# Feature-map attention of one layer: values and state as stationary column groups, scores round the row groups, all chunks in one pipeline

## The chip, the cores and the metric

One core of a Trainium2 chip runs the whole program. The metric is the device time of one execution in microseconds (us). The kernel before took 7748.44 us in the median of three runs (7725.37 to 7758.1).

The engines are TensorE (PE; its loads of the stationary operand are shown apart, as PEld), VectorE (DVE), ScalarE (ACT), GpSimd (POOL) and SyncE (SP, which issues the DMAs). Each works through its own list of instructions in order; they meet at semaphores.

## The reference, cut to what matters

The program is four layers of attention and feed-forward, each followed by a layer norm, over 4 sequences of 1024 tokens of 128 numbers. The change touches the attention of the fourth layer alone:

```python
B, N, D, H = 4, 1024, 128, 8           # as the kernel runs it; DK = DV = 16, DF = 32
def _hedgehog(x, w, b):
    y = einsum('bhnd,ed->bhne', x, w) + b
    return concatenate([exp(y), exp(-y)], axis=-1)     # 32 features a head
q, k = _hedgehog(q, fmq_w, fmq_b), _hedgehog(k, fmk_w, fmk_b)
def step(S, inp):                       # causal linear attention, chunk by chunk
    qi, ki, vi = inp
    attn = where(mask, einsum('bhcd,bhed->bhce', qi, ki), 0.0)
    intra = einsum('bhce,bhev->bhcv', attn, vi)
    inter = einsum('bhcd,bhdv->bhcv', qi, S)
    S = S + einsum('bhcd,bhcv->bhdv', ki, vi)
    return (S, intra + inter)
# then RMS norm over the 16 values of a head (weight rms_w), times Wo, plus x
```

## The kernel before, in words

`transformer` runs the stages one after another, each a function with a block of five instruction lists. Only `hedgehog` (L1728) is touched, and two constants that it loads. The stage starts when SP issues its 11 loads (L1778) and ends with the last sum into `x_tok` (L1972); the layer norm after it starts with L107.

The stage walks over 8 chunks of 512 tokens (2 of each sequence, `n` = 0 and 1), each of 4 tiles of 128 tokens. The 8 heads are 2 groups of 4; a group's features lie as 4 x 32 = 128 partitions. Per chunk:

- `features` (L1835): four 128x512 products of the weights and the tokens into the four banks `p_a`; ScalarE takes the exponential into `feat` (L1812).
- `values` (L1844, L1846): the values of a tile (128 columns) and the two turned key features into `p_m`; VectorE copies all 384 columns into `vf` (L1937).
- `scores` (L1859): for two tiles at once, keys by queries of each head, 32 rows of the array each, the eight products of a head in a row; VectorE masks the four banks into `attn` (L1943).
- `mix` (L1874, L1877): features times `state` with 64 columns, and for each head the masked scores as the stationary operand with 16 columns of values moving, into `p_o`; tokens lie on the partitions. ScalarE copies `p_o` into `o` (L1818). Then the state product `p_s` (L1882); TensorE waits for its own product and counts `s_tile`. VectorE masks it by head and adds it to `state` (L1950, L1953).
- norm: POOL squares `o` (L1792), VectorE sums (L1959) and scales (L1962), POOL takes the root by a power (L1794), VectorE multiplies (L1964).
- `tail`: TensorE turns the result (L1894), ScalarE copies it into `oT` (L1803), TensorE projects (L1898), VectorE adds it to `x_tok` (L1972).

The order of each engine's list is written by hand, inside a loop over the 4 sequences. The first chunk's `norm(0)` stands in VectorE's list behind `values(1, 0)` and ahead of the first masks of the second chunk; its `tail(0)` follows the second tile of the second chunk. `norm(1)`, `tail(1)` and `result(1)` stand at the end of each sequence, ahead of the next one's features.

Of the kernel before, what the change touches and what calls it, by code (L numbers as in the profile page):

```python
# [10 lines left out]
ALU = mybir.AluOpType  # L11
# [1716 lines left out]
def hedgehog(nc, g):  # L1728
    HEADS, DV, GROUPS, HG = 8, 16, 2, 4
    DF = 2 * DV  # L1730
    GV = HG * DV
    SCALE = DF ** -0.5
    with Phase(nc, "hh") as ph:
# [3 lines left out]
        wvT = ph.sb("wvT", [P, D])  # L1737
# [8 lines left out]
        vf = ph.sb("vf", [P, 2, D + GROUPS * P])  # L1746
        attn = ph.sb("attn", [P, 2, HG, 2 * GROUPS, P])
        state = ph.sb("state", [P, GROUPS, GV])
        update = ph.sb("update", [P, GROUPS, GV])
        o = ph.sb("o", [P, 2, CH])  # L1750
# [7 lines left out]
        p_m = ph.ps("m", [P, D + GROUPS * P])  # L1758
        p_o = ph.ps("o", [P, D])
# [4 lines left out]
        s_m, s_vf, s_tile = ph.sem("m"), ph.sem("vf"), ph.two("tile")  # L1764
        s_att, s_mask = ([ph.sem(f"{n}{h}") for h in range(HG)] for n in ("att", "mask"))
        s_o, s_oc, s_sraw, s_upd, s_state = (ph.sem(n) for n in ("o", "oc", "sraw", "upd", "state"))
        s_sq, s_pow, s_var, s_rstd, s_on, s_ot, s_otc, s_y, s_res = (
            ph.sem(n) for n in ("sq", "pow", "var", "rstd", "on", "ot", "otc", "y", "res"))
        STEPS = TB + 1
        with nc.Block() as block:  # L1770
# [10 lines left out]
            @block.gpsimd  # L1781
            def _(pool):
                with pool.Fori(0, BATCH) as b:
                    for n in range(2):
                        c = b * 2 + n

                        pool.wait_ge(s_tile[n], b * 4)
                        pool.tensor_copy(xs[:, n, :], g.xT[:, bass.ds(c * CH, CH)]).then_inc(s_xs, 1)
                    for n in range(2):
                        c = b * 2 + n  # L1790
                        pool.wait_ge(s_oc, c * 4 + 4)
                        pool.tensor_tensor(osq[:, n], o[:, n], o[:, n], ALU.mult).then_inc(s_sq, 1)  # L1792
                        pool.wait_ge(s_var, c + 1)
                        pool.tensor_tensor(rstd[:, n], var[:, n], g.minus_half[:, 0:CH // DV], ALU.pow).then_inc(s_rstd, 1)  # L1794

            @block.scalar
            def _(act):
                act.wait_ge(s_bias, 2)
                with act.Fori(0, BATCH) as b:
                    def tail(n):  # L1800
                        c = b * 2 + n
                        act.wait_ge(s_ot, c + 1)
                        act.activation(oT[:, n], p_y[:], ACT.Copy).then_inc(s_otc, 1)  # L1803

                    for n in range(2):
                        c = b * 2 + n

                        act.wait_ge(s_tile[n], b * 4)
                        for f in range(2 * GROUPS):
                            act.wait_ge(s_feat, c * 4 + (f + 1))  # L1810
                            kind = f // GROUPS
                            act.activation(feat[:, n, f, :], p_a[f][:], ACT.Exp, bias=bias[:, kind:kind + 1],  # L1812
                                           scale=sign[:, 0:1]).then_inc(s_exp, 1)
                        act.wait_ge(s_sq, c)
                        act.wait_ge(s_on, c)
                        for i in range(4):
                            act.wait_ge(s_o, c * 4 + (i + 1))
                            act.activation(o[:, n, i * D:(i + 1) * D], p_o[:], ACT.Copy, scale=SCALE).then_inc(s_oc, 1)  # L1818
                            if n == 1 and i == 1:
                                tail(0)  # L1820
                    tail(1)

            @block.tensor
            def _(pe):
                pe.wait_ge(s_in, 176)
                for k in range(2):
                    pe.matmul(p_a[k][:, 0:GROUPS * P], wqk[:, k], feature_w[:, k], start=True, stop=True).then_inc(s_w, 1)
                pe.wait_ge(s_wc, 3)
                with pe.Fori(0, BATCH) as b:
                    def features(n):  # L1830
                        c = b * 2 + n
                        for f in range(2 * GROUPS):
                            pe.wait_ge(s_mask[f], c * 2)
                            kind, group = f // GROUPS, f % GROUPS
                            pe.matmul(p_a[f][:], w[:, kind, group * P:(group + 1) * P], g.xT[:, bass.ds(c * CH, CH)],  # L1835
                                      start=True, stop=True).then_inc(s_feat, 1)

                    def values(n, i):
                        t = b * TB + (4 * n + i)
                        pe.wait_ge(s_vf, t)  # L1840
                        if i == 0:
                            pe.wait_ge(s_xs, b * 2 + (n + 1))
                            pe.wait_ge(s_exp, b * 8 + (4 * n + 4))
                        pe.matmul(p_m[:, 0:D], xs[:, n, i * P:(i + 1) * P], wvT[:], start=True, stop=True)  # L1844
                        for group in range(GROUPS):
                            mm = pe.transpose(p_m[:, D + group * P:D + (group + 1) * P],  # L1846
                                              feat[:, n, GROUPS + group, i * P:(i + 1) * P], g.ident[:])
                        mm.then_inc(s_m, 1)

                    def scores(n, pair):  # L1850
                        for h in range(HG):

                            pe.wait_ge(s_mask[h], b * 4 + (2 * n + pair))
                            rows = slice(DF * h, DF * h + DF)
                            for u in range(2):
                                cols = slice((2 * pair + u) * P, (2 * pair + u + 1) * P)
                                for group in range(GROUPS):
                                    at = (u * GROUPS + group) * P
                                    mm = pe.matmul(p_a[h][:, at:at + P], feat[rows, n, GROUPS + group, cols],  # L1859
                                                   feat[rows, n, group, cols], start=True, stop=True)  # L1860
                            mm.then_inc(s_att[h], 1)

                    def mix(n, i):
                        t = b * TB + (4 * n + i)
                        pair, u = i // 2, i % 2
                        pe.wait_ge(s_vf, t + 1)
                        pe.wait_ge(s_state, b * STEPS + (4 * n + i + 1))
                        if u == 0:
                            for h in range(HG):
                                pe.wait_ge(s_mask[h], b * 4 + (2 * n + pair + 1))  # L1870
                        pe.wait_ge(s_oc, t)
                        for group in range(GROUPS):
                            out = p_o[:, group * GV:(group + 1) * GV]
                            pe.matmul(out, feat[:, n, group, i * P:(i + 1) * P], state[:, group, :], start=True, stop=False)  # L1874
                            for h in range(HG):
                                col = group * GV + h * DV
# [1169 lines left out]
```

## Time and profile before

| | |
|---|---|
| median of three runs (lowest, highest) | 7748.44 us (7725.37, 7758.1) |
| the profiled execution's own time | 7728.69 us |
| its span | 7726.9 us |
| TensorE busy in the span | 6234.7 us (81%) |
| VectorE, ScalarE, GpSimd busy | 4905.8, 3502.5, 3068.1 us |
| mean granted TensorE clock | 0.899 of full speed |

The profile is one execution on the chip. A row of the timeline gives the start in us, the time until the last of a run of like instructions ends, the engine, the line in the kernel, what it writes and reads, and how many there were; in brackets stands how long the engine had been idle and what released it. [...] An f32 matmul leaves two records, an f32 transpose one; a burst's length has the duration of its last record in it. A shape such as 128*32 128x64 means 128 rows by 32 columns of the array, and an operand of 128 partitions by 64 columns moving through.

### The profile page before, as it was taken

The numbers are of one execution on the slowest core, as the hardware profiler recorded it, in microseconds if no ns is written. First come the engines' busy times: TensorE is split into PE (matmuls) and PEld (weight loads), VectorE is DVE, ScalarE is ACT, GpSimd is POOL, SyncE is SP. The second block draws the span as 40 slices with busy tenths as digits, with TensorE's granted clock in tenths as the row PEclk, the third lists the DMA queues.
The fourth block names the chain that finished last, engine by engine and source line by source line (L and its number), as shares of the span: only waits on it lengthen the run. The fifth ranks groups of instructions, "written<-read, shape, count | busy, mean of one in ns | idle before, by whom it ended". The sixth has DMA issues, their size and how long they took to land. (4 is left out here: it accounts for less than half of the span.)

```text
span 7726.9 us, 223077 instructions
## 1 busy us (share of the span) xinstructions
PE 6234.7 (81%) x85066; PEld 4219.1 (55%) x85066; DVE 4905.8 (63%) x8518; ACT 3502.5 (45%) x5692; POOL 3068.1 (40%) x1935
## 2 busy tenths in 40 slices
PE   7999998638978777758877887788688878877885
PEld 4666665415756555645554555455455545554553
DVE  4888885362134542238875786687578768866885
ACT  4888885213334431014543553455345435534552
POOL 0000000000010001127865784687378648846882
PEclk8999998769988975569999999999899999999998
DMA  4000000000000000012222222222222222222222
GB/s 134 18 18 19 19 19 19 5 0 22 0 8 2 2 2 4 0 42 65 67 67 56 65 67 64 59 67 66 57 65 68 59 64 67 68 64 59 68 66 56
DMA packets 383157, 335.36 MB, mean 43 GB/s; under 512 B 175655, under 2 KB 270026, under 8 KB 381642
## 3 DMA queue, kind: packets, MB, share of 16 engines
q1 hardware_dynamic: 382794, 330.30, 17.0%
q8 instruction: 255, 4.18, 0.2%
q14 instruction: 108, 0.88, 0.0%
HBM read 79.16 MB, written 50.34 MB: 17 GB/s over the span
## 5 line engine op out<-in xcount | busy, mean ns | idle before, releaser
L2251 PE MATMUL loc_p_w<-layer_wqkv,loc_sT 128*128 128x512 f32 x2304 | 1203.3, 632 | 14.5 <-DVE loc_part L2378 13.6
L2575 POOL TENSOR_TENSOR loc_rnorm<-loc_floor,minus_half 128x16 f32<-128x16 f32 x384 | 1117.5, 2910 | 222.0 <-DVE loc_floor L2391 198.6
L2567 POOL TENSOR_TENSOR loc_rot<-loc_rot,loc_part 128x512 f32<-128x512 f32 x768 | 975.2, 1282 | 464.8 <-DVE loc_part L2378 463.4
L2376 DVE TENSOR_TENSOR loc_rot<-loc_p_w,layer_table 128x512 f32<-128x512 f32 x768 | 527.5, 687 | 626.0 <-ACT loc_square L2480 573.8
L496 DVE CUSTOM_DVE_ANT_0 att_biased<-att_p_s,time_bias 128x1024 f32<-128x1024 f32 x512 | 625.6, 1222 | 175.8 <-PE att_p_s L428 99.2
L546 ACT ACTIVATE att_probs<-att_biased,att_least 128x1024 f32<-128x1024 f32 x512 | 590.7, 1154 | 179.9 <-DVE att_least L496 170.5
L2480 ACT ACTIVATE loc_square<-loc_p_w 128x512 f32<-128x512 f32 x768 | 460.1, 599 | 453.4 <-PE loc_p_w L2251 453.4
L437 PE MATMUL att_p_t<-ident,att_probs 128*128 128x128 f32 x4096 | 564.6, 275 | 26.8 <-DVE att_pT L504 14.7
L437 PEld LDWEIGHTS att_p_t<-ident,att_probs 128*128 128x128 f32 x4096 | 468.8, 141 | 168.9 <-issue 59.4
L2251 PEld LDWEIGHTS loc_p_w<-layer_wqkv,loc_sT 128*128 128x128 f32 x2304 | 376.0, 197 | 277.3 <-ACT loc_v L2488 121.5
L2378 DVE TENSOR_TENSOR loc_part<-loc_p_w,layer_table 128x512 f32<-128x512 f32 x768 | 523.1, 681 | 0.0
L2257 PE MATMUL loc_p_x<-ident,loc_probs 128*128 128x128 f32 x1536 | 215.5, 285 | 355.8 <-ACT loc_probs L2496 353.0
L2582 POOL TENSOR_TENSOR loc_qn<-loc_rot,loc_rnorm 128x1024 f32<-128x1024 f32 x192 | 483.1, 2516 | 35.0 <-POOL loc_rnorm L2575 31.0
L2385 DVE TENSOR_REDUCE loc_power<-loc_square 128x8 f32<-128x512 f32 x768 | 477.7, 664 | 0.0
L583 POOL COPY att_v<-v_all 128x64 f32 (+1 forms) x64 | 15.1, 237 | 1124.7 <-PE att_p_o L449 1124.7
L2318 PEld LDWEIGHTS loc_p_x<-layer_wo,loc_oT 128*128 128x128 f32 x3072 | 368.1, 196 | 151.6 <-ACT loc_oT L2468 149.4
L2488 ACT ACTIVATE loc_v<-loc_p_w 128x512 f32<-128x512 f32 x384 | 229.5, 598 | 468.5 <-PE loc_p_w L2251 468.5
L2468 ACT ACTIVATE loc_oT<-loc_p_x 128x512 f32<-128x512 f32 x384 | 209.3, 595 | 471.2 <-PE loc_p_x L2257 471.2
L2257 PEld LDWEIGHTS loc_p_x<-ident,loc_probs 128*128 128x128 f32 x1536 | 169.4, 143 | 462.8 <-issue 362.1
L2318 PE MATMUL loc_p_x<-layer_wo,loc_oT 128*128 128x128 f32 x3072 | 403.1, 286 | 9.5 <-ACT loc_oT L2468 9.5
L504 DVE COPY att_pT<-att_p_t 128x512 f32<-128x512 f32 x512 | 351.1, 686 | 2.7 <-PE att_p_t L437 2.7
L2304 PE MATMUL loc_p_o<-loc_vw,loc_pT 64*32 64x64 f32 x24576 | 310.8, 225 | 46.8 <-issue 41.8
(409 smaller groups left out, 12533.3 us busy)
## 6 DMA issues: line engine op xcount, KB each, us to landing
loc_vw<-loc_v SPq DMA_DIRECT2D x3060, 64.0 KB, 2.0
loc_slot<-mirror SPq DMA_DIRECT2D x384, 32.0 KB
mirror<-x_tok SPq DMA_DIRECT2D x192, 64.0 KB
gff_slot<-mirror SPq DMA_DIRECT2D x96, 128.0 KB, 2.4
mirror<-x_tok SPq DMA_DIRECT2D x48, 256.0 KB, 2.3
layer_wqkv<-in_L_ffn_Wqkv SPq DMA_DIRECT2D x7, 1536.0 KB, 8.0
q_terms<-prj_parts SPq DMA_DIRECT2D x24, 384.0 KB, 3.2
att_q<-q_terms SPq DMA_DIRECT2D x64, 144.0 KB
```

What stands on the lines that cost most here:

```text
L437: mm = pe.transpose(p_t[n][:, j * P:(j + 1) * P], probs[:, t % 2, kt * P:(kt + 1) * P], g.ident[:])
L496: dve.tensor_tensor_reduce(biased[:, t % 2, :], p_s[t % 2][:], g.time_bias[:, TB - 1 - t:TB - 1 - t + SEQ], 1.0, -NEG, ALU.add, ALU.min, l ...
L546: act.activation(probs[:, t % 2, :], biased[:, t % 2, :], ACT.Exp, bias=least[:, t % 2:t % 2 + 1], scale=-1.0)\
L2251: pe.matmul(p_w[n % 2][:], sT[:, s, :], wqkv[:, m * CH:(m + 1) * CH], start=True, stop=True).then_inc(s_w, 1)
L2318: mm = pe.matmul(p_x[0][:, 0:D], oT[:, pair, :], wo[:, pair, :], start=(pair == 0), stop=(pair == PAIRS - 1))
L2376: dve.tensor_tensor(rot[:, m], x, cos.to_broadcast([P, HH, LOCAL_DH]), ALU.mult)
L2378: dve.tensor_tensor(part[:, m].rearrange("p h (a d) -> p h a d", a=2), swapped, sin.rearrange("p b (a d) -> p b a d", a=2).to_broadcast([P ...
L2385: dve.tensor_reduce(power[:, m * HH:(m + 1) * HH], square[:, m], AX.X, ALU.add).then_inc(s_red, 1)
L2480: act.activation(square[:, ORDER[n]].rearrange("p h d -> p (h d)"), p_w[n % 2][:], ACT.Square)\
L2567: pool.tensor_tensor(rot[:, m], rot[:, m], part[:, m], ALU.add).then_inc(s_add, 1)
L2575: pool.tensor_tensor(rnorm[:, half], floor_[:, half], g.minus_half[:, 0:LOCAL_HEADS], ALU.pow).then_inc(s_pow, 1)
L2582: pool.tensor_tensor(qn[:], rot[:, 0:2].rearrange("p a h d -> p (a h) d"), across(rnorm[:, 0:LOCAL_HEADS], LOCAL_DH), ALU.mult).then_inc(s ...
```

## The change

What it does:

- `mix` swaps the roles. The state and the values become the stationary operands, 32 columns a head (16 values and 16 zeros), each head in its own column group; features and masked scores move through with 128 columns. `p_o` then holds values on the partitions and tokens along the columns. ScalarE copies it into `mixed`, TensorE turns it back into `p_o` (`turn_back`), and ScalarE copies the 16 true columns of each head into `o`. For this the values are padded from 128 to 256 columns (`wvT`, `vf`, `p_m`, `state`, `update`, `p_s` grow with them).
- `scores` goes round the four row groups instead of head by head.
- The loop over sequences becomes one pipeline over the 8 chunks: the features of chunk c+1 are made in chunk c, norm and output of chunk c-1 run in chunk c. The first and last two chunks are written out, the loop covers the middle.
- The self-wait and `s_tile` go.

The diff, cut (the waits of ScalarE and POOL are left out; the calls show their order):

```diff
-    GV = HG * DV
+    GV = HG * DF
+    ALLV = GROUPS * GV
...
+        def chunks(eng, prologue, body, ending):
+            prologue()
+            for n in range(2):
+                body(0, n, True)
+            with eng.Fori(0, BATCH - 2) as it:
+                for n in range(2):
+                    body(it + 1, n, True)
+            for n in range(2):
+                body(BATCH - 1, n, n == 0)
+            ending(2 * BATCH - 1, 1)
...
             def _(pool):
+                def body(b, n, more):
+                    c = b * 2 + n
+                    if more and not first(c):
+                        copy_x(c + 1, 1 - n)
+                    if not first(c):
+                        squares(c - 1, 1 - n)
+                        roots(c - 1, 1 - n)
...
             def _(act):
+                def keep_mixed(c, i):
+                    act.wait_ge(s_o, c * 4 + (i + 1))
+                    act.activation(mixed[:], p_o[:], ACT.Copy, scale=SCALE).then_inc(s_mixed, 1)
+                def keep_turned(c, n, i):
+                    act.wait_ge(s_tb, c * 4 + (i + 1))
...
+                    act.activation(o[:, n, i * D:(i + 1) * D].rearrange("p (a v) -> p a v", v=DV),
+                                   p_o[:].rearrange("p (a v) -> p a v", v=DF)[:, :, 0:DV], ACT.Copy).then_inc(s_oc, 1)
...
+                def body(b, n, more):
+                    c = b * 2 + n
+                    if not first(c):
+                        keep_turned(c - 1, 1 - n, 3)
+                    for i in range(2):
+                        keep_mixed(c, i)
+                        keep_turned(c, n, i)
+                    keep_mixed(c, 2)
+                    if not first(c):
+                        keep_normed(c - 1, 1 - n)
+                    keep_turned(c, n, 2)
+                    if more:
+                        features(c + 1, 1 - n)
+                    keep_mixed(c, 3)
...
             def _(pe):
-                        pe.matmul(p_m[:, 0:D], xs[:, n, i * P:(i + 1) * P], wvT[:], start=True, stop=True)
+                    pe.matmul(p_m[:, 0:ALLV], xs[:, n, i * P:(i + 1) * P], wvT[:], start=True, stop=True)
...
+                    for u in range(2):
+                        cols = slice((2 * pair + u) * P, (2 * pair + u + 1) * P)
                         for group in range(GROUPS):
+                            at = (u * GROUPS + group) * P
+                            for h in range(HG):
+                                rows = slice(DF * h, DF * h + DF)
+                                mm = pe.matmul(p_a[h][:, at:at + P], feat[rows, n, GROUPS + group, cols],
+                                               feat[rows, n, group, cols], start=True, stop=True)
...
-                            pe.matmul(out, feat[:, n, group, i * P:(i + 1) * P], state[:, group, :], start=True, stop=False)
-                            for h in range(HG):
-                                col = group * GV + h * DV
-                                mm = pe.matmul(p_o[:, col:col + DV], attn[:, pair, h, u * GROUPS + group, :],
-                                               vf[:, i % 2, col:col + DV], start=False, stop=(h == HG - 1))
...
+                        for h in range(HG):
+                            pe.matmul(p_o[h * DF:(h + 1) * DF, tokens], state[:, group, h * DF:(h + 1) * DF],
+                                      feat[:, n, group, i * P:(i + 1) * P], start=True, stop=False)
+                        for h in range(HG):
+                            col = group * GV + h * DF
+                            mm = pe.matmul(p_o[h * DF:(h + 1) * DF, tokens], vf[:, i % 2, col:col + DF],
+                                           attn[:, pair, h, u * GROUPS + group, :], start=False, stop=True)
...
-                        pe.wait_ge(s_sraw, t + 1)
-                        pe.sem_inc(s_tile[n], 1)
...
+                def turn_back(c, i):
+                    pe.wait_ge(s_mixed, c * 4 + (i + 1))
+                    for group in range(GROUPS):
+                        tokens = slice(group * P, (group + 1) * P)
+                        mm = pe.transpose(p_o[:, tokens], mixed[:, tokens], g.ident[:])
+                    mm.then_inc(s_tb, 1)
...
+                def body(b, n, more):
+                    c = b * 2 + n
+                    values(c, n, 0)
+                    scores(c, n, 0)
+                    values(c, n, 1)
+                    if not first(c):
+                        turn_back(c - 1, 3)
+                    mix(b, n, 0)
+                    values(c, n, 2)
+                    turn_back(c, 0)
+                    mix(b, n, 1)
+                    scores(c, n, 1)
+                    turn_back(c, 1)
+                    values(c, n, 3)
+                    mix(b, n, 2)
+                    if not first(c):
+                        turn_normed(c - 1, 1 - n)
+                    turn_back(c, 2)
+                    if more:
+                        features(c + 1)
+                    if not first(c):
+                        out_project(c - 1, 1 - n)
+                    mix(b, n, 3)
...
             def _(dve):
+                def body(b, n, more):
+                    c = b * 2 + n
...
+                    values(c, n, 0)
+                    mask(c, 0)
+                    values(c, n, 1)
+                    if not first(c):
+                        powers(c - 1, 1 - n)
+                    update_state(b, n, 0)
+                    values(c, n, 2)
+                    update_state(b, n, 1)
+                    mask(c, 1)
+                    values(c, n, 3)
+                    if not first(c):
+                        normalise(c - 1, 1 - n)
+                    update_state(b, n, 2)
+                    if not first(c):
+                        result(c - 1)
+                    update_state(b, n, 3)
...
-    c["c_own_head"] = (q // 32 == np.arange(64)[None] // 16).astype(f32)
+    c["c_own_head"] = (q // 32 == k // 32).astype(f32)
...
+    a["L3_attn_WvT"] = np.pad(i["L3_attn_Wv"].T.reshape(D, 8, 16), [(0, 0), (0, 0), (0, 16)]).reshape(D, 256)
```

## Rows read from the trace of the kernel before

**Rows 1.** Stretches: length; PE, PEld, DVE, ACT, POOL busy (instructions); granted clock; DMA share, GB/s.

```profile
2971.28:2987.57 16.29, 7.97 (x12) 3.43 (x13) 1.40 (x5) 3.11 (x4) 1.16 (x2) 0.57 0.15 39
2987.57:3193.05 205.48, 161.92 (x784) 139.73 (x785) 48.58 (x98) 19.25 (x36) 29.02 (x12) 0.58 0.00 0
...
3377.16:3390.47 13.31, 3.74 (x15) 2.85 (x14) 2.83 (x6) 0.60 (x1) 6.47 (x2) 0.50 0.00 0
sum 419.19, PE 324.22 PEld 278.15 DVE 98.03 ACT 38.51 POOL 57.62; mean PE 81.06 PEld 69.54 DVE 24.51 ACT 9.63 POOL 14.40
```

**Rows 2.** Waits of TensorE, 2987.57 to 3377.16: total us, times, longest.

```profile
PE hh_p_o L1874 <- DVE hh_attn L1943: 29.5, 8, 6.9
PE hh_p_y L1894 <- DVE hh_on L1964: 25.2, 3, 8.4
```

**Rows 3.** Timeline of the norm in one sequence, and at a sequence's end.

```profile
3030.88 5.43 POOL L1794 TENSOR_TENSOR hh_rstd<-hh_var,minus_half 128x32 f32<-128x32 f32 x1 [8.70 <-DVE hh_var L1962]
...
3036.34 0.69 DVE L1964 TENSOR_TENSOR hh_on<-hh_o,hh_rstd 128x512 f32<-128x512 f32 x1 [5.54 <-POOL hh_rstd L1794]
3036.95 2.48 DVE L1943 TENSOR_TENSOR hh_attn<-hh_p_a,hh_causal 128x512 f32<-128x512 f32 x4
...
3039.68 0.66 PE L1874 MATMUL hh_p_o<-hh_state,hh_feat 128*128 128x64 f32 x2 [6.90 <-DVE hh_attn L1943]
...
3183.44 1.12 PE L1894 MATMUL hh_p_y<-ident,hh_on 128*128 128x128 f32 x4 [8.41 <-DVE hh_on L1964]
```

**Rows 4.** Timeline of TensorE's bursts, at either clock.

```profile
3131.11 2.82 PE L1859 MATMUL hh_p_a<-hh_feat 32*128 32x128 f32 x32
...
3157.47 5.13 PE L1859 MATMUL hh_p_a<-hh_feat 32*128 32x128 f32 x32
...
3191.16 0.19 PEld L1835 LDWEIGHTS hh_p_a<-xT,hh_w 128*128 128x128 f32 x1 [0.24 <-issue]
...
3196.23 0.27 PE L1859 MATMUL hh_p_a<-hh_feat 32*128 32x128 f32 x1
...
3197.86 1.02 PE L1877 MATMUL hh_p_o<-hh_vf,hh_attn 128*128 128x16 f32 x8
...
3202.14 1.83 PE L1877 MATMUL hh_p_o<-hh_vf,hh_attn 128*128 128x16 f32 x8
```

**Rows 5.** Groups of the stage: busy us, mean ns of one, idle before.

```profile
L1943 DVE TENSOR_TENSOR hh_attn<-hh_p_a,hh_causal 128x512 f32<-128x512 f32 x64 | 42.0, 687 | 20.7 <-PE hh_p_a L1859 20.7
...
L1812 ACT ACTIVATE hh_feat<-hh_p_a,hh_bias,hh_sign 128x512 f32<-128x512 f32 x32 | 24.9, 777 | 46.0 <-PE hh_p_a L1835 45.1
...
L1937 DVE COPY hh_vf<-hh_p_m 128x384 f32<-128x384 f32 x32 | 17.8, 555 | 63.7 <-PE hh_p_m L1846 63.7
...
L1950 DVE TENSOR_TENSOR hh_update<-hh_p_s,hh_own_head 128x128 f32<-128x128 f32 x32 | 9.3, 292 | 151.3 <-PE hh_p_s L1882 151.3
...
L1818 ACT ACTIVATE hh_o<-hh_p_o 128x128 f32<-128x128 f32 x32 | 8.9, 277 | 283.4 <-PE hh_p_o L1877 283.4
...
L1803 ACT ACTIVATE hh_oT<-hh_p_y 128x512 f32<-128x512 f32 x8 | 4.8, 597 | 48.6 <-PE hh_p_y L1894 48.6
...
L1924 DVE COPY hh_w<-hh_p_a 128x256 f32<-128x256 f32 x2 | 0.8, 424 | 1.2 <-PE hh_p_a L1827 1.2
```

**Rows 6.** Timeline of TensorE in the multilevel stage: its mix, first and last burst.

```profile
2413.69 0.32 PE L1444 MATMUL mla_p_o<-mla_pT,mla_vx 128*32 128x64 f32 x8 [0.47 <-DVE x_tok L1686]
...
2415.36 0.32 PE L1446 MATMUL mla_p_o<-mla_pT,mla_vw 128*32 128x64 f32 x8
2415.62 0.71 PE L1395 MATMUL mla_p_x<-mla_wv,mla_xs 128*128 128x128 f32 x4
```

**Rows 7.** Granted clock by stretch: after features, then on, and the multilevel stage.

```profile
3026.20:3034.00 7.80, 5.71 (x44) 3.94 (x42) 1.33 (x3) 2.03 (x3) 3.12 (x1) 0.94 0.00 0
3034.00:3080.00 46.00, 31.52 (x148) 29.78 (x148) 11.33 (x23) 1.71 (x5) 8.33 (x3) 0.50 0.00 0
...
2318.04:2897.50 579.46, 453.27 (x7874) 326.59 (x7873) 283.49 (x606) 246.57 (x412) 30.32 (x95) 0.85 0.01 2
```

More of the change, by code:

```diff
@@ L1782, in _, with copy_x @@
             def _(pool):
[L1783 to L1794, printed above, removed]
+                def copy_x(c, n):
+                    if not early(c):
+                        pool.wait_ge(s_m, c * 4 - 4)
+                    pool.tensor_copy(xs[:, n, :], g.xT[:, bass.ds(c * CH, CH)]).then_inc(s_xs, 1)
@@ L1799, in _, with features @@
[L1799 to L1821, printed above, removed]
+                def features(c, n):
+                    if not early(c):
+                        act.wait_ge(s_sraw, c * 4 - 4)
+                    for f in range(2 * GROUPS):
+                        act.wait_ge(s_feat, c * 4 + (f + 1))
+                        kind = f // GROUPS
+                        act.activation(feat[:, n, f, :], p_a[f][:], ACT.Exp, bias=bias[:, kind:kind + 1],
+                                       scale=sign[:, 0:1]).then_inc(s_exp, 1)
@@ new lines, in features, with values @@
+                def features(c):
+                    for f in range(2 * GROUPS):
+                        if not first(c):
+                            pe.wait_ge(s_mask[f], c * 2)
+                        kind, group = f // GROUPS, f % GROUPS
+                        pe.matmul(p_a[f][:], w[:, kind, group * P:(group + 1) * P], g.xT[:, bass.ds(c * CH, CH)],
+                                  start=True, stop=True).then_inc(s_feat, 1)
+                def values(c, n, i):
+                    t = c * 4 + i
+                    if not first(t):
+                        pe.wait_ge(s_vf, t)
+                    if i == 0:
+                        pe.wait_ge(s_xs, c + 1)
+                        pe.wait_ge(s_exp, c * 4 + 4)
+                    pe.matmul(p_m[:, 0:ALLV], xs[:, n, i * P:(i + 1) * P], wvT[:], start=True, stop=True)
+                    for group in range(GROUPS):
+                        mm = pe.transpose(p_m[:, ALLV + group * P:ALLV + (group + 1) * P],
+                                          feat[:, n, GROUPS + group, i * P:(i + 1) * P], g.ident[:])
+                    mm.then_inc(s_m, 1)
@@ new lines, in out_project, with prologue @@
+                def out_project(c, n):
+                    pe.wait_ge(s_otc, c + 1)
+                    for i in range(4):
+                        mm = pe.matmul(p_y[:, i * D:(i + 1) * D], oT[:, n, i * P:(i + 1) * P], woT[:],
+                                       start=True, stop=True)
+                    mm.then_inc(s_y, 1)
+                def prologue():
+                    pe.wait_ge(s_in, 176)
+                    for k in range(2):
+                        pe.matmul(p_a[k][:, 0:GROUPS * P], wqk[:, k], feature_w[:, k], start=True, stop=True).then_inc(s_w, 1)
+                    pe.wait_ge(s_wc, 3)
+                    features(0)
@@ new lines, in values, with mask @@
+                def values(c, n, i):
+                    t = c * 4 + i
+                    dve.wait_ge(s_m, t + 1)
+                    if not (isinstance(t, int) and t < 2):
+                        dve.wait_ge(s_sraw, t - 1)
+                    dve.tensor_copy(vf[:, i % 2], p_m[:]).then_inc(s_vf, 1)
+                def mask(c, pair):
+                    for h in range(HG):
+                        dve.wait_ge(s_att[h], c * 2 + (pair + 1))
+                        dve.tensor_tensor(attn[:, pair, h], p_a[h][:].rearrange("p (a q) -> p a q", q=P),
+                                          causal[:].unsqueeze(1).to_broadcast([P, 2 * GROUPS, P]), ALU.mult)\
+                           .then_inc(s_mask[h], 1)
@@ L1993, with ending @@
+                def ending(c, n):
+                    powers(c, n)
+                    normalise(c, n)
+                    result(c)
+                chunks(dve, prologue, body, ending)
 DEPTH, LOCAL_HEADS, LOCAL_DH, WINDOW = 6, 16, 64, 32
```

256 lines of the change are left out of this document (114 added, 142 removed).

## The prediction, on record before the result

> **What bounds the kernel now.** I read the time in stretches first, because only one stage of many is touched. The stage `hedgehog` takes 419.2 us of the 7726.9 us span [rows 1]; nothing outside it is edited, so the change can win at most that. [...]
>
> The waits come next. In the steady part TensorE's matmuls stand 29.5 us for the masked scores (8 times) and 25.2 us for the normalised output [rows 2]. The timeline shows one cause for both: POOL's root (L1794) takes 5.43 us, VectorE sits 5.54 us for it inside `norm`, the four masks stand behind it in VectorE's order, and TensorE stands 6.90 us behind the masks [rows 3]. At the end of each batch the same root is waited for directly, 8.41 us [rows 3]. Eight chunks, four of each sort.
>
> Last the durations of TensorE's own groups. At 2.4 GHz a 512-column f32 record takes 0.43 us (its load 0.19, after 0.24 idle behind the load before [rows 4]); so 256 columns are 0.213 us and 128 columns 0.107 us (an f32 matmul is two records, a transpose one). The `mix` matmuls move only 16 columns, yet eight of them take 1.02 us at the high and 1.83 us at the low clock [rows 4], that is 0.107 and 0.22 us a record: the price is the 128-column stationary operand, not the data. The scores, eight records per row group in turn, take 2.82 and 5.13 us a pair of tiles [rows 4].
>
> **The change, part by part**, at 2.4 GHz unless said; one chunk of four tiles, along TensorE's order in `body`.
>
> *Mix.* 20 records with 128 stationary columns become 32 records with 32 stationary columns and 128 moving ones, four column groups beside each other. The trace has this very form in the multilevel stage, with 64 moving columns: 16 groups of eight records start 0.111 us apart [rows 6], which is 2 x 64 columns per group: all four column groups run at once. So with 128 columns I take 2 x 0.213 x 2 head groups = 0.85 us a tile. Bounds: 0.85, and 32 x 0.107 = 3.4 us if nothing overlaps. I take the first, since that row is the same form. Leaving the 32-column form costs 0.15 us (2415.36 + 0.11 to 2415.62 [rows 6]); I charge 0.15 at each entry to scores and mix except where a wait precedes it, and at each exit from mix.
>
> *Scores.* The same 32 records, now round the row groups: eight per row group, 8 x 0.107 = 0.85 us if four run at once; bounds 0.85 and today's 2.6 (2.82 less the last one's end). In today's order neighbouring heads already overlap: 32 x 0.107 would be 3.4. I take 0.85. The last record ends 0.16 us after its place (0.27 long, [rows 4]).
>
> *Values, state.* The values matmul moves 256 columns: 2 x 0.213 + 2 transposes 0.21 = 0.64 us. The state product is 4 x 0.107 = 0.43 us as before, its data now as wide as its weights. VectorE pays: the copy from PSUM grows from 384 to 512 columns, 0.56 to 0.69 us (mask L1943 is that size), update and add from 0.29 to 0.42 us each (L1924 is 256 columns) [rows 5]; per chunk 4 x (0.69 + 0.84) + 8 x 0.69 + about 2.2 for norm and result (three operations of 512 columns, one small) = 13.8 us, under TensorE's time, so it counts only where TensorE waits.
>
> *Added.* Per tile a ScalarE copy of 256 columns (between 0.28 and 0.60 [rows 5], 0.39 by columns), two transposes (0.21), a second ScalarE copy (0.28, strided; bound 0.28 to 0.39). There is one `p_o`, so `mix` of the next tile waits for that copy. ScalarE sums to some 6.5 us a chunk.
>
> *Moved.* Norm and output of chunk c-1 run inside chunk c. VectorE starts `powers` about 5 us into the chunk, after the first masks; the root ends at about 11.3 us; `normalise` stands behind the second masks at about 13 us. So the 5.43 us are hidden, with 1.7 us to spare; behind a late root would stand the update of tile 2 and with it mix of tile 3. The x copy is ahead of the squares on POOL and waits for nothing late. The self-wait after each state product goes; I count nothing for it. ScalarE's `keep_normed` waits for TensorE's turn; behind it stands the copy for which mix of tile 3 waits, and the features' 3.4 us lie between. SP issues the same 11 loads; two of them double, 96 KB more. The stage's first stretch moves 39 GB/s [rows 1], so at most 2.5 us; at least nothing, since the loads run side by side and the number of issues stays. I take nothing.
>
> *Sum of a chunk.* Values 0.64. Scores 0.15 + 0.85 + 0.16 = 1.16. Four masks 2.48 and 0.25 until TensorE starts (3036.95 + 2.48 to 3039.68 [rows 3]): 2.73; the next values and a turn back hide in it. Mix of tile 0 until mix of tile 1: mix 0.85, exit 0.15, state 0.43, values 0.64, turn back 0.21 + 0.16, ScalarE 0.04 + 0.28, start 0.20 = 2.96; the 0.39 us copy hides behind state and values. Mix 1, exit, state, entry, scores: 0.85 + 0.15 + 0.43 + 0.15 + 0.85 + 0.16 = 2.59. Masks again 2.73. Mix 2 and state 1.43. Turn normed 0.43, turn back 0.21, features 8 x 0.43 = 3.44, projection 0.85: 4.93; the exponentials (0.78 us each, L1812 [rows 5]) run under projection and mix. Mix 3 and state with entry and exit 1.58. Together **20.75 us** at 2.4 GHz. At 1.2 GHz the TensorE terms (14.8 us) double: **35.5 us**.
>
> *The clock.* It is what I can price least. Today it rises after the features and falls while `mix` loads weights for 16 columns, or in the wait for the root: 0.94 in 3026 to 3034, 0.50 from there to 3080 [rows 7]. Both go: `mix` moves full columns, and the longest wait left is for masks, 2.7 us less some 0.9 of work in it. The multilevel stage has the same kind of mix between its own waits, and a granted clock of 0.85 [rows 7], that is 2.4 GHz for 0.70 of the time. With that, a chunk is 1 / (0.70/20.75 + 0.30/35.5) = 23.7 us.
>
> *Stage.* 16.3 us until the first values as now [rows 1], 8 x 23.7 = 189.6, less norm and output missing in the first chunk and features in the last (4.7, at this clock 5.5), plus the last turn back 0.6, plus squares to result at the end, 13.3 as now [rows 1]: 214 us. Saved: 419.2 - 214 = 205 us. The profiled execution took 7728.7 us, so 7523 by it; it lies near the low end of the three runs (7725.4 to 7758.1), and I set the forecast against their median 7748.4: **7543 us**.
>
> [...]
>
> **The rivals.** (a) *The low clock stays.* If the mask waits, twice a chunk, drop the clock each time, the chunk goes to 35.5 us: 16.3 + 284 - 9 + 14 = 305 us, 114 saved, **7634**. For it: today's stage is at 0.58. Against: the features alone raise it each time, and the two causes of falling go. (b) *The single `p_o` becomes the bound.* If for the other three tiles, too, copy, turn back and second copy lie bare (0.39 + 0.16 + 0.21 + 0.16 + 0.28 + 0.30 = 1.5 us), a chunk is 25.2 us at the high clock and near 40 at the low, and with half the time at each 30.9: 16.3 + 247 - 6 + 14 = 271 us, **7600**. Against: state, values, scores or features stand between in TensorE's order. (c) *The groups don't overlap, and the kernel gets slower.* Then the 192 records per chunk of mix and scores take 0.213 us each at 1.2 GHz instead of 0.053, and the clock has no cause to rise (today's row groups in turn ran 5.1 us at the low level without raising it [rows 4]): 35.5 + 30.7 = 66.2 us a chunk, 551 us, 132 more, **7880**. It decides from a chunk of 49.7 us, 0.127 us a record. Against it are [rows 6]. (d) *The norm isn't hidden after all*: a root later than `normalise` by 3 us adds 24 us, 7567, inside the range.
>
> **How the numbers follow.** The forecast, with (d), has 0.70, (a) 0.13, (b) 0.12, (c) 0.05. With the high clock throughout: 16.3 + 166 - 4.7 + 13.9 = 191.5 us, 228 saved, 7520, and with the spread of the runs (23 below the median) about 7495: the low end. Scores at today's price add 8 x 2 x 1.8 = 28 us, 7571; (b) 7600: the high end is 7605. Outside stay (a) and (c). Within 0.5% (39 us, about what a measurement of this kernel can tell from no change) lies only the edge of (c), a chunk between 45 and 54 us: 0.02; slower 0.04; faster 0.94.
>
> **What would show it.** Eight records of mix within 0.22 us at the high clock; 32 score records within 1.1 us; the wait for `hh_on` gone from TensorE's list; a granted clock near 0.85 in the stage and chunks 21 to 26 us apart; the mask wait as the longest one left, about 1.9 us. I am wrong if column groups of 128 columns start one by one, if the clock stays near 0.55, if ScalarE's copies head TensorE's waits, or if time moves outside the stage.

## The result, and the profile after

The changed kernel took 7523.22 us in the median of four runs (7514.95 to 7527.44), the kernel before beside it 7742.34 us in four (7725.37 to 7758.1): 0.9716 of the time, 95% interval [0.9701, 0.9731]. The forecast was 7543 us, the range 7495 to 7605. The profiled execution took 7524.32 us with a span of 7522.5 us.

First the time by stretches: the first loads up to the first values, the pipeline, the end, and below them two chunks of the pipeline. Columns are those of [rows 1].

```profile
2961.43:2977.41 15.98, 7.78 (x12) 3.44 (x13) 1.53 (x5) 3.11 (x4) 1.16 (x2) 0.58 0.17 46
2977.41:3152.99 175.58, 142.00 (x1996) 106.59 (x1996) 102.10 (x191) 46.30 (x99) 48.92 (x20) 0.97 0.01 1
3152.99:3166.01 13.02, 3.19 (x12) 2.49 (x12) 2.48 (x5) 0.60 (x1) 6.55 (x2) 0.61 0.00 0
sum 204.58, PE 152.97 PEld 112.52 DVE 106.11 ACT 50.00 POOL 56.63; mean PE 50.99 PEld 37.51 DVE 35.37 ACT 16.67 POOL 18.88
...
3020.90:3044.46 23.56, 19.21 (x255) 14.51 (x253) 13.18 (x25) 6.24 (x13) 7.07 (x3) 0.93 0.01 2
3044.46:3065.95 21.49, 17.68 (x254) 13.23 (x253) 12.93 (x24) 6.24 (x13) 7.08 (x3) 1.00 0.01 2
```

The stage went from 419.19 [rows 1] to 204.58 us, 214.6 less. TensorE's busy time halved, from 324.22 to 152.97 us, although it now runs more matmuls; the granted clock of its steady part went from 0.58 to 0.97. One chunk at the full clock takes 21.49 us; one in which the clock fell for a while takes 23.56. It fell in three of the eight, the first one (0.92, and without a norm 21.9 us long), the third and the seventh (0.93). The sums of the other engines changed by less than 12 us each. The rest of the program, of which nothing is edited, took 7307.7 us in the profile before (7726.9 less 419.2) and 7317.9 after. Over all profiled executions of this study it lay between 7290.6 and 7331.9 us. So the stage's own length tells more of this change than the whole time does, and the experiments are read by it: each is one profile, and where a kernel was profiled twice its stage came out within 0.1 us (the changed kernel) and 1.8 us (e7).

Next TensorE's waits in the pipeline (total us, times, longest):

```profile
PE hh_p_o L1944 <- DVE hh_attn L2029: 26.5, 16, 1.8
PE hh_p_o L1944 <- ACT hh_o L1858: 3.7, 8, 0.5
PE hh_p_m L1909 <- DVE hh_vf L2024: 2.2, 3, 1.0
```

The 8.4 us waits for the normalised output inside the pipeline [rows 2] are gone (one is left, 8.8 us, at the stage's end), and the waits for masks are 1.8 us at most instead of 6.9. Last the timeline of one chunk, the rows that carry its sum:

```profile
3044.46 0.60 PE L1909 MATMUL hh_p_m<-hh_wvT,hh_xs 128*128 128x256 f32 x2
...
3045.20 1.17 PE L1925 MATMUL hh_p_a<-hh_feat 32*128 32x128 f32 x32
...
3046.39 2.48 DVE L2029 TENSOR_TENSOR hh_attn<-hh_p_a,hh_causal 128x512 f32<-128x512 f32 x4
...
3049.13 0.43 PE L1944 MATMUL hh_p_o<-hh_feat,hh_state 128*32 128x128 f32 x8 [1.47 <-DVE hh_attn L2029]
3049.35 0.43 PE L1948 MATMUL hh_p_o<-hh_attn,hh_vf 128*32 128x128 f32 x8
...
3050.14 0.71 PE L1953 MATMUL hh_p_s<-hh_vf 128*128 128x128 f32 x4
...
3050.36 5.43 POOL L1818 TENSOR_TENSOR hh_rstd<-hh_var,minus_half 128x32 f32<-128x32 f32 x1 [1.27 <-DVE hh_var L2047]
...
3052.18 0.43 PE L1944 MATMUL hh_p_o<-hh_feat,hh_state 128*32 128x128 f32 x8 [0.46 <-ACT hh_o L1858]
...
3057.76 0.43 PE L1944 MATMUL hh_p_o<-hh_feat,hh_state 128*32 128x128 f32 x8 [1.73 <-DVE hh_attn L2029]
3058.03 0.68 DVE L2053 TENSOR_TENSOR hh_on<-hh_o,hh_rstd 128x512 f32<-128x512 f32 x1
```

Eight records of `mix` start 0.22 us before the next eight (3049.13, 3049.35), 27 ns a record; 32 score records end 1.17 us after they began, a little over the 1.1 forecast. POOL's root runs from 3050.36 to 3055.79, under `mix` of the first two tiles and the second scores, and `normalise` begins at 3058.03, behind the second masks. Two readings of [rows 4] hold here, too. The kernel issues 16 score products a pair of tiles, and the row has 32 records; the four transposes of a chunk's `turn_normed` leave four (L1969). And the eight `mix` records are given 0.43 us though the next eight start after 0.22: the length has the last record's own duration in it.

### The profile page after: what moved, and what is told of

It reads as the page before. It is cut to its first block and busy times, and to the rows that moved or that the text cites. A ratio compares the mean times of both kernels' runs of the same rounds, so it can differ in the third digit from the quotient of the medians.

```text
span 7522.5 us, 223906 instructions
## 1 busy us (share of the span) xinstructions
PE 6083.1 (81%) x85514; PEld 4069.2 (54%) x85514; DVE 4899.4 (65%) x8518; ACT 3517.6 (47%) x5724; POOL 3068.4 (41%) x1935
```

## Experiments

**Theories.** (1) Two causes had held the clock down, the 16-column `mix` and the waits for the root, and only taking away both brings the gain. (2) The pipeline alone is the gain. (3) The new form of `mix` alone is. All lengths below are those of the stage in a profiled execution, with its mean granted clock; the changed kernel stands at 204.6 us and 0.92, and at 204.7 and 0.92 in a second profile.

| | order before | pipeline |
|---|---|---|
| old `mix`, scores round | e4: 409.1 us, 0.60 | e2: 278.0 us, 0.76 |
| new `mix`, scores round | e3: 294.0 us, 0.83 | changed kernel: 204.6 us, 0.92 |

The stages of e4 and e3 (e2's and the changed kernel's stand further down and above):

```profile
2961.54:3370.62 409.08, 285.03 (x1572) 239.77 (x1572) 95.02 (x200) 38.55 (x72) 57.65 (x24) 0.60 0.01 2
```

```profile
2958.80:3252.81 294.01, 171.15 (x2020) 121.63 (x2020) 108.36 (x200) 50.84 (x104) 58.52 (x24) 0.83 0.01 3
```

### The scores' order: e1 and e4

```diff
-for u: for group: for h:      # e1: scores of the changed kernel head by head
+for h: for u: for group:
```

> The changed kernel with the scores of a head in a row again, as before the change. The length compared is that of the stage, from the first load to the last sum into x_tok: 419.2 us before, 204.6 us changed. If the round order is worth what the prediction charged for it (1.8 us a pair of tiles at the high clock, 16 pairs), the stage takes about 233 us. If the masks are what is waited for, the order is worth nothing: in both kernels the first mask starts 1.19 us after the first score at the high clock and the four take 2.48 us, and the products that TensorE has left fit under them; then 202 to 208 us.

```profile
2964.16:3165.74 201.58, 174.14 (x2020) 135.19 (x2020) 107.57 (x200) 50.01 (x104) 56.66 (x24) 0.94 0.02 5
...
3054.21 2.82 PE L1925 MATMUL hh_p_a<-hh_feat 32*128 32x128 f32 x32
...
3055.40 2.49 DVE L2028 TENSOR_TENSOR hh_attn<-hh_p_a,hh_causal 128x512 f32<-128x512 f32 x4 [0.20 <-PE hh_p_a L1925]
...
PE hh_p_o L1943 <- DVE hh_attn L2028: 1.6, 3, 0.9
```

Above are e1's stage, the start of a pair and what is left of TensorE's waits for masks. The scores take 2.82 us instead of 1.17, and the stage is 3 us shorter, 0.4 us below the second outcome's range. The first mask starts 1.19 us after the first score (3055.40 less 3054.21), just as in the changed kernel (3046.39 less 3045.20), because the first head is done by then; the three other heads are made while VectorE masks, which takes 2.48 us in any case. The time only moves from the wait for masks (26.5 us to 1.6) into matmuls, and with TensorE at work instead of waiting the clock stayed at 1.00 in the steady part, where the changed kernel fell to 0.92 or 0.93 in three chunks of eight. That is where the 3 us come from: at the full clock e1's chunks are no shorter (21.9 us against 21.5). In the old kernel (e4, the same edit the other way round):

> The kernel before with one part of the change alone: scores round the row groups. By the rows at face value (5.1 us a pair of tiles at the low clock down to 1.7, 16 pairs) the stage falls from 419.2 to about 365 us. If the masks bound it, only the pairs at the low clock gain, about 1 us each since the masks then start one after another at 0.61 instead of 1.02 us: 400 to 415 us.

It gave 409.1 us at 0.60, 10 us less than before and inside the second outcome's range. So going round the row groups is worth nothing in the pipeline, and little outside it.

### One part without the other: e2 and e3

```diff
+pe.matmul(p_o[:, group*GV:(group+1)*GV], feat[...], state[:, group, :], ...)   # e2
+pe.matmul(p_o[:, col:col+DF], attn[...], vf[:, i%2, col:col+DF], ...)          # for each head
-keep_mixed, turn_back
```

> The changed kernel, pipeline and all, but mix in the old form: masked scores and features stationary with 128 columns, values moving (32 columns, since the padding stays), tokens on the partitions, no turn back and one ScalarE copy a tile. Theory 1, both parts are needed, because narrow moving data keep the clock low: granted clock 0.55 to 0.7 and a stage of 320 to 360 us. Theory 2, the pipeline alone pays, because the wait for the root was what let the clock fall: clock above 0.85; mix 2.1 instead of 0.85 us a tile at the high clock, less the turn back, so 215 to 235 us.

```diff
+features(c); pair 0; [masks of pair 0 behind norm(c-1) if n == 1]; mix 0, 1; tail(c-1)   # e3
+pair 1; mix 2, 3; if n == 1: norm, turn and projection of c
```

> The changed kernel's mix, scores and turn back, but norm, output and features in the order of the kernel before: each chunk's features at its start, the first chunk's norm ahead of the second one's masks, the second one's norm and output at the end of the sequence. Theory 1, both parts are needed: about 7 + 13 us of waiting for the root a sequence come back, 80 us, and some of the clock: 290 to 330 us, clock 0.7 to 0.85. Theory 3, the form of mix alone pays: below 240 us.

The waits of e3, in the steady part:

```profile
PE hh_p_o L1940 <- DVE hh_attn L2022: 56.2, 16, 8.6
PE hh_p_y L1965 <- DVE hh_on L2046: 27.5, 3, 9.3
```

Against e4, the new `mix` alone takes away 115 us, the pipeline alone 131, both 204. e3 lies in the range that theory 1 gave it, e2 (278.0 us) in none, below theory 1's and above theory 2's: none of the three theories holds as stated. Each part gains most of its worth alone, and they share some 42 us. A small part of these may be the self-wait, which is gone in e2 and e3 alike and was not taken away by itself: TensorE stood 6.8 us for its own `p_s` in e4's stage. The padding is in both, too. In e3 the waits for the root are there as in [rows 2], 8.6 and 9.3 us at the longest, and the clock is 0.83 all the same; in e2 they are gone and it is 0.76.

### What in the old mix costs: e8, e10, e5

e8 is e2 with the masked scores multiplying all 128 columns of a group's values instead of a head's 32: the same weight loads in the same number, only wider data.

```diff
-pe.matmul(p_o[:, col:col+DF], attn[...], vf[:, i%2, col:col+DF], ...)
+pe.matmul(p_o[:, group*GV:(group+1)*GV], attn[...], vf[:, i%2, group*GV:(group+1)*GV], ...)
```

> The kernel of e2 (pipeline, old form of mix; stage 278.0 us at a clock of 0.76) with 128 columns of values moving past each masked score instead of 32: the values of all four heads of the group go through, so the sums of heads are mixed up and this kernel leaves the separation of heads out. The loads of the stationary operand and the order of all work are the same; only the moving data are wider, within the time that the load takes anyway (0.107 us a record at the high clock). If narrow moving data keep the clock low, the clock goes above 0.9 and the stage falls to 225 to 240 us. If the mask waits or the loads themselves keep it low, nothing moves: 270 to 285 us at 0.76.

Stage of e2 and of e8, then eight records of e2 at the high and at the low clock, then of e8:

```profile
2966.25:3244.27 278.02, 227.55 (x1572) 188.95 (x1572) 107.91 (x200) 37.75 (x72) 56.55 (x24) 0.76 0.01 3
...
3106.08 0.98 PE L1945 MATMUL hh_p_o<-hh_vf,hh_attn 128*128 128x32 f32 x8
...
3122.00 1.75 PE L1945 MATMUL hh_p_o<-hh_vf,hh_attn 128*128 128x32 f32 x8
```

```profile
2969.68:3216.88 247.20, 191.50 (x1572) 159.54 (x1572) 108.78 (x200) 37.74 (x72) 56.55 (x24) 0.90 0.01 4
...
3063.14 1.06 PE L1944 MATMUL hh_p_o<-hh_vf,hh_attn 128*128 128x128 f32 x8
```

The waits for masks, of e2 and then of e8:

```profile
PE hh_p_o L1941 <- DVE hh_attn L2022: 26.9, 16, 2.0
```

```profile
PE hh_p_o L1941 <- DVE hh_attn L2021: 29.0, 16, 2.0
```

Four times the data costs 1.06 instead of 0.98 us for eight records, and the stage gets 31 us shorter, since the granted clock is 0.90 instead of 0.76; the waits for masks are 2.0 us at the longest in both. That is the clean case for one cause: narrow data behind full weight loads, with the loads and the waits left alone. It missed its expectation by 7 us, and the clock ended at 0.90 where above 0.9 was expected; part of what I had laid on the clock belongs to the column groups. From e8 to the changed kernel 42.6 us are left. A tile's `mix` is 20 records of 0.107 = 2.14 us there and about 0.86 here; 32 tiles of 1.28 us are 41 us. The turn back and ScalarE's second copy, which the changed kernel adds, hardly show by this; that last step is worked out, not tried.

The same edit to the kernel before (64 columns):

> The kernel before (stage 419.2 us, granted clock 0.58) with 64 columns of values moving past each masked score instead of 16, in the order and with the loads of before: the values of all four heads of the group go through, so this kernel leaves the separation of heads out. It splits the low clock of the kernel before between its two suspects, the narrow data of mix and the waits for the root. If the narrow data carry it, the clock rises above 0.75 and the stage falls to 340 to 375 us, though the waits stay. If the waits alone carry it, 410 to 420 us at 0.6.

```profile
2965.99:3360.06 394.07, 298.60 (x1572) 254.39 (x1572) 96.83 (x200) 38.55 (x72) 57.65 (x24) 0.62 0.01 2
...
PE hh_p_y L1893 <- DVE hh_on L1963: 33.3, 4, 8.4
PE hh_p_o L1874 <- DVE hh_attn L1942: 30.0, 9, 6.9
```

25 us less, between the two outcomes expected, and the clock only went from 0.58 to 0.62: in the old order wide data are not enough. Where the 25 us lie shows by chunk, from first values to first values: a sequence's first chunk and its second, which waits for the root, in the kernel before and then in e10.

```profile
3090.93:3130.47 39.54, 36.65 (x185) 31.09 (x185) 9.72 (x20) 4.22 (x8) 1.04 (x1) 0.61 0.00 0
3130.47:3193.05 62.58, 43.66 (x208) 37.85 (x209) 14.56 (x29) 5.41 (x10) 13.47 (x5) 0.56 0.00 0
```

```profile
3078.06:3111.56 33.50, 30.59 (x184) 25.58 (x185) 9.45 (x20) 4.22 (x8) 1.04 (x1) 0.75 0.00 0
3111.56:3173.80 62.24, 43.32 (x209) 37.71 (x209) 14.56 (x29) 5.42 (x10) 13.47 (x5) 0.56 0.00 0
```

Nearly all of them come from the first chunks; the second ones stay at 0.56, wide data or not. So with the old `mix` in the old order the wait for the root undoes what wide data give. But e3, with the same waits, has 0.83 (0.78 and 47 to 48 us in its second chunks), and the wide old `mix` without the waits 0.90. What the new `mix` has that e10 lacks, beyond the width, isn't separated by these runs.

e5 keeps everything and only orders the 32 `mix` records of a tile head by head, so that one column group's eight follow each other, instead of round the column groups:

```diff
-for group: { for h: state product;  for h: masked product }
+for h: for group: { state product; masked product }
```

> The changed kernel with the same 32 records a tile in mix, but the eight of one column group in a row, then the next group's. If column groups overlap only when neighbouring instructions go to different groups, a tile takes about 2.6 us at the high clock as the scores by head did, instead of 0.85: 56 us more, 260 us, and more if the clock falls. If TensorE looks far enough ahead to fill the other groups, 205 us as it is. If the groups never overlapped, 3.4 us would be the price in either order, and nothing changes either; the bursts' starts tell these two apart.

```profile
2959.90:3206.46 246.56, 194.95 (x2020) 154.42 (x2020) 106.20 (x200) 50.03 (x104) 56.66 (x24) 0.94 0.01 4
...
3075.24 0.38 PE L1945 MATMUL hh_p_o<-hh_feat,hh_state 128*32 128x128 f32 x2 [1.73 <-DVE hh_attn L2028]
...
3075.67 0.41 PE L1945 MATMUL hh_p_o<-hh_feat,hh_state 128*32 128x128 f32 x4
...
3077.29 0.38 PE L1947 MATMUL hh_p_o<-hh_attn,hh_vf 128*32 128x128 f32 x2
3077.60 0.71 PE L1952 MATMUL hh_p_s<-hh_vf 128*128 128x128 f32 x4
```

From the first `mix` record to the state product it is 2.36 us (3075.24 to 3077.60), against 1.01 in the changed kernel (3049.13 to 3050.14). The stage took 246.6 us at 0.94: 42 us more for the same 1024 records, 32 tiles of 1.35 us. The gain of the column groups is therefore concurrency, and the order of issue makes it. It was less than the 56 us expected. By the bursts of four records, where one head's records end and the next head's begin, two column groups still run beside each other.

### Longer waits for masks: e6

```diff
+dve.tensor_tensor(spare[:, pair, h], p_a[h][...], causal[...], ALU.mult)   # ahead of each mask
```

> The changed kernel with every mask product made twice, the first time into a spare tile: VectorE's four masks take 5 instead of 2.5 us, twice a chunk. It tests rival (a), that the mask waits drop the clock. If the clock holds, 16 x 2.5 = 40 us are added: 245 us at a clock of 0.9 or more. If waits of 4 us let it fall, TensorE's work in each chunk is dearer by up to 14.8 us for the part at the low level: 270 to 340 us, clock 0.6 to 0.8.

```profile
2980.43:3254.16 273.73, 183.66 (x2020) 136.34 (x2020) 144.40 (x264) 50.01 (x104) 56.69 (x24) 0.77 0.01 3
...
PE hh_p_o L1945 <- DVE hh_attn L2032: 65.1, 16, 4.5
```

The stage takes 273.7 us, 69 more, not the 40 of a clock that holds: the second outcome, at the low edge of its range. The waits grew by 38.6 us (65.1 less 26.5), as reckoned; the other 30 us are TensorE's own work, 183.66 instead of 152.97 us for the same records, at 0.77 instead of 0.92. Waits of 4.5 us twice a chunk bring the clock down where waits of 1.8 us leave it up but for parts of three chunks. The mechanism of rival (a) exists, and the changed kernel stands at most 2.7 us of wait away from it.

### Using the wait, and shortening it: e7 and e9

The wait for masks is what is left, so e7 puts TensorE's turn and projection of chunk c-2 into it, one chunk later than the changed kernel has them; e9 also takes the fourth mask from VectorE (ScalarE copies it out of PSUM, POOL multiplies).

```diff
+turn_normed(c-2) after turn_back(c-1, 3); out_project(c-2) after values(c, 3)   # e7
+raw <- p_a[3] on ScalarE; attn[:, pair, 3] <- raw * causal on POOL               # e9: e7 and this
```

> The changed kernel with turn and projection one chunk later still, the turn of chunk c-2 in the first mask wait of chunk c and its projection in the second, and all eight chunks written out. If TensorE's list is the chain and its mask waits (1.5 to 1.9 us each) are free room, 0.43 + 0.85 us a chunk come off: about 9 us, 195 us. If something else ends last there (VectorE's state update, ScalarE's exponentials before the next chunk's values), nothing: 203 to 206 us.

> Turn and projection in the mask waits of the chunk after next (stage 193.3 us in its first run): 193 to 196 us, and 8 to 12 us below the changed kernel by the clock on the wall if nothing outside the stage answers.

> The kernel of e7 with the fourth mask of each pair taken from VectorE: ScalarE copies the scores out of PSUM (0.60 us), POOL multiplies (about 1.04 us as its squares), VectorE keeps three (1.87 us); POOL's root and the normalisation go behind the second masks. If the masks are what TensorE still waits for (19.2 us over 16 waits in e7), 16 x 0.6 us come off: 184 us. If copy and product end later than the three masks, or VectorE and POOL slow each other, 190 to 196 us.

> The changed kernel itself, for comparison on the same chip: stage 202 to 208 us, 7515 to 7530 us.

The stages of the second runs of e7, of e9 and of the changed kernel, on one chip, and what TensorE waits for in e7 and e9:

```profile
2961.95:3157.08 195.13, 152.23 (x2020) 111.32 (x2020) 106.22 (x200) 50.77 (x104) 56.64 (x24) 0.92 0.02 5
...
PE hh_p_o L1941 <- DVE hh_attn L2028: 19.2, 16, 1.8
```

```profile
2973.71:3160.18 186.47, 149.13 (x2020) 108.45 (x2020) 100.58 (x184) 59.45 (x120) 75.98 (x40) 0.94 0.02 5
...
PE hh_p_o L1961 <- POOL hh_attn L1816: 11.8, 16, 1.4
...
3050.76 1.27 POOL L1816 TENSOR_TENSOR hh_attn<-hh_raw,hh_causal 128x512 f32<-128x512 f32 x1 [3.99 <-ACT hh_raw L1860]
```

```profile
2971.13:3175.83 204.70, 153.18 (x2020) 112.49 (x2020) 106.18 (x200) 50.06 (x104) 56.67 (x24) 0.92 0.02 5
```

e7 takes 193.3 and 195.1 us, 11.3 and 9.6 below the changed kernel where 9 were expected; the waits for masks went from 26.5 to 19.2 us. e9 takes 186.5, with chunks 19.4 us apart and the clock at 1.00 in its steady part. That is 2.5 us above the better outcome and below the worse one's range: POOL's product took 1.27 us instead of 1.04 and is now what TensorE waits for. In whole times on that chip: before 7734.9 us; changed kernel 7512.56 (0.9712, [0.9689, 0.9734]); e7 7497.62 (0.9684, [0.9656, 0.9713]); e9 7492.92 (0.9695, [0.9675, 0.9714]). The changed kernel's median lies 2 us below its range, and e7's is 15 us below the changed kernel's where 8 to 12 were expected, but the three intervals overlap: the stages show the 18 us that e9 gains on the changed kernel, the whole times by themselves don't.

## Why the prediction was right

**The bound.** Right: what could be won lay in one stage, in TensorE's work, its clock (0.58 [rows 1]) and its waits for the root. Taking away the old `mix` alone (e3) or the waits alone (e2) is worth over 110 us each, with the self-wait in either.

**Mix.** Right. Predicted 0.85 us a tile, measured 4 x 0.22 = 0.88 at most (3049.13 to 3050.14 is 1.01 with the exit). The other bound, 32 records of 0.107 us one after another, as in rival (c), would have made this 3.4 us. e5 comes nearer to 3.4, at 2.2 us, but by the order of issue alone. The rows of the multilevel stage [rows 6] had shown the overlap of this form.

**The chunk at the high clock.** Predicted 20.75 us, measured 21.49 at a granted clock of 1.00. By steps, measured against predicted: values with entry 0.74 (0.79); scores until the first mask 1.19 (1.01); masks until `mix` 2.74 (2.73); `mix` 0 to `mix` 1 3.05 (2.96); to the second scores 1.65 (1.58); scores 1.20 (1.01); masks 2.73 (2.73); `mix` 2 to `mix` 3 6.63 (6.51); to the next values 1.56 (1.43). Half of the 0.74 us lies in the two bursts of scores, whose last record ended 1.17 us after the first began and not 1.01; the rest is spread in steps of at most 0.13. No step failed.

**Scores.** The duration was nearly right, its worth wrong: today's order was priced at 28 us more in the pipeline, and e1 measured 3 us less. The step forgot that VectorE starts on the first head, so that head by head the rest lies under the masks. It was a bound of the range, not the forecast.

**The clock.** No run shows a frequency, so the prediction's 2.4 and 1.2 GHz are in none of them: the profiles give the clock as a share of full speed, here 1.00 or 0.50 (in e2 eight records of the old `mix` took 0.98 us at the one, 1.75 at the other), and the sums hold with these in their place. The term that was mis-sized: 0.85 taken from the multilevel stage, 0.97 measured in the steady part. It made the chunk 23.7 us where 22.3 came out on the mean (two took 23.5 and 23.6 at 0.93, the others with a chunk behind them 21.5 to 22.4), 8 x 1.4 = 11 us. The forecast of the stage was 214 us, and 204.6 came out. The neighbour stage was a poor measure: e6 shows that the clock of this kind of chunk hangs on the length of its waits (0.77 with 4.5 us at the longest, 0.92 with 1.8), and ours are shorter than 2 us.

**Hidden work.** Right. The norm's powers begin 4.9 us into the chunk (5), the root ends at 11.3 (11.3), `normalise` begins at 13.6 (13); VectorE's wider operations took 0.69 and 0.42 us as taken from [rows 5], ScalarE's copies 0.38 and 0.28. The doubled loads cost nothing: 15.98 us until the first values (16.3). The end took 13.02 (13.3).

**Rivals.** (b): TensorE waits 3.7 us in all, once a chunk, for the copy out of `p_o`, as the sum had it and not four times. (c): e5 shows what half of the overlap is worth, 42 us, and with that the stage is still 173 us shorter than before; none at all was not tried. (a) did not happen, and e6 shows it setting in, in part, when the waits are 4.5 us long. (d) did not happen: the root ended 2.2 us before `normalise` began.

**The rest.** The forecast was set against the median of three runs, 7748.4, not the profiled 7728.7; with the latter it was 7523. The stage saved 9 us more than forecast and the unedited rest took 10 us more than in the profile before, so that 7523 comes so near to the profiled 7524.3 is partly luck, and the 20 us between forecast and result are mostly the choice of base.

## What to carry to other kernels

When a matmul moves fewer columns than its stationary operand has, swap the roles, so that the wide operand moves: behind stationary operands of 128 columns eight records took 1.02 us with 16 columns moving [rows 4], 0.98 with 32 (e2) and 1.06 with 128 (e8), and narrow data held the clock down as well (e2 to e8, 31 us for one slice; little of it where long waits stayed, e10). Put independent column groups next to each other in the order of issue (e5 lost 42 us without), and price a reordering by when its consumer can start, not by when the last record ends (e1: 1.19 us in either order, the last record at 2.82 instead of 1.17). After that look at the longest wait that is left, fill it with work of an older chunk and keep it short, because a long one costs its own length and then the clock (e6: 38.6 us of wait, then 30 us of TensorE's work).

## What the runs showed of the hardware that was not expected

- Four 128 x 32 column groups overlapped in full as neighbours in order and in part one after the other: 27 ns a record when issued round the groups (changed kernel, 0.22 us for eight), about 70 when issued group by group (e5, 2.2 us for 32), 107 for a full array (e8's 128 columns moving, 1.06 us for eight with the last one's own duration).
- The granted clock followed what moves and not only how busy TensorE looks: 0.76 with 227.55 of 278.0 us busy and 32 columns moving (e2), 0.90 with 191.50 of 247.2 and 128 columns (e8). In the old order 64 columns instead of 16 brought it from 0.58 to 0.62 only (e10).
- Waits of 1.8 us left the clock at 0.97 on the mean, 4.5 us brought the stage to 0.77. Three chunks of eight fell to 0.92 or 0.93, the same three in both profiles of the changed kernel, each within 1.3 us of the end of a wait for masks; why these three isn't settled. With the same longest wait the clock fell in one chunk of e7 in one profile and in two in the other; in e1 and e9, where it was 0.9 and 1.4 us, none fell.
- In e9 `normalise` took 1.07 us on VectorE while POOL copied (3046.17 to 3046.78), 0.68 in the changed kernel:

```profile
3046.17 0.61 POOL L1806 COPY hh_xs<-xT 128x512 f32<-128x512 f32 x1
3046.25 1.07 DVE L2072 TENSOR_TENSOR hh_on<-hh_o,hh_rstd 128x512 f32<-128x512 f32 x1 [1.80 <-POOL hh_rstd L1822]
...
3124.12 0.69 DVE L2072 TENSOR_TENSOR hh_on<-hh_o,hh_rstd 128x512 f32<-128x512 f32 x1 [1.79 <-POOL hh_rstd L1822]
```

In the one chunk in which POOL has no copy behind the root it took 0.69 us (the last row), and 1.57 beside a product of 1.04 us on POOL (3143.55); there and in the row above it ended about 0.55 us after POOL's instruction did. So POOL's work at the same time goes with the delay; what the two engines share wasn't tried.
